# GpSimd waits, and the split of the first normalised tokens moves, in the last attention unit of a transformer layer

## The diff under test

In the last unit GpSimd waits, before pair 4, until VectorE has normalised the first tokens. The low parts of these move from GpSimd to VectorE, behind its gain and offset. ScalarE makes the first high part behind its exponentials of key tile 14 and the three others behind those of tile 15.

```diff
@@ -1108,6 +1108,8 @@
         OP_AT = {(NU - 1, 2 * (KT - 2 + n) + 1) if n < 2 else (NU, (n - 2) * 4 // 3): divmod(n, len(SPLIT))
                  for n in range(TT * len(SPLIT))}
         TURN_AT = {(NU, 2 * (KT - FT + f) + 1): f for f in range(FT)}
+        FIRST_HIGH_AT = {KT - 2: (0,), KT - 1: range(1, FT)}
+        STAND_STILL_AT = 4
 
         def first_use(unit):
 
@@ -1249,6 +1251,9 @@
                     for u in range(BODY):
                         unit = it * BODY + u + 1
                         for j in range(PAIRS):
+                            if unit == NU and j == STAND_STILL_AT:
+
+                                pool.wait_ge(first_norm, TT)
                             if j == LONG:
                                 add_to_group(unit, u, j)
                             else:
@@ -1256,9 +1261,6 @@
                             if j == MULTIPLY_AFTER:
                                 multiply(unit - 1)
                         split_low(unit - 1, u % 2)
-                for f in range(FT):
-                    pool.wait_ge(first_hi, f + 1)
-                    pool.tensor_tensor(first.h[:, 1, f, :], first.hf[:, f, :], first.h[:, 0, f, :], ALU.subtract).then_inc(first_lo, 1)
 
             @block.scalar
             def _(act):
@@ -1282,6 +1284,10 @@
 
                     act.wait_ge(o_stored[par], 32 * (pair + 1))
                     act.activation(ohl[:, par, 0, :], of[:, :], ACT.Copy).then_inc(ohi_ready, 1)
+
+                def first_high(f):
+                    act.wait_ge(first_hf, f + 1)
+                    act.activation(first.h[:, 0, f, :], first.hf[:, f, :], ACT.Copy).then_inc(first_hi, 1)
 
                 for it in range(NBG // 2):
                     for u in range(BODY):
@@ -1305,9 +1311,9 @@
                                 copy_sums(unit - 1)
                             if kt == KT - 2:
                                 split_high(unit - 1, u % 2, it * (BODY // 2) + u // 2)
-                for f in range(FT):
-                    act.wait_ge(first_hf, f + 1)
-                    act.activation(first.h[:, 0, f, :], first.hf[:, f, :], ACT.Copy).then_inc(first_hi, 1)
+                            if unit == NU and kt in FIRST_HIGH_AT:
+                                for f in FIRST_HIGH_AT[kt]:
+                                    first_high(f)
                 copy_outputs(NU)
                 copy_sums(NU)
 
@@ -1387,6 +1393,10 @@
                         dve.wait_ge(first_t, f + 1)
                         dve.tensor_scalar(first.hf[:, f, :], max_ps[:, (f + 1) % RING, :], keep["gain"][:, 1, 0, f:f + 1],
                                           keep["off"][:, 1, 0, f:f + 1], ALU.mult, ALU.add).then_inc(first_hf, 1)
+                    for f in range(FT):
+                        dve.wait_ge(first_hi, f + 1)
+                        dve.tensor_tensor(first.h[:, 1, f, :], first.hf[:, f, :], first.h[:, 0, f, :], ALU.subtract)\
+                           .then_inc(first_lo, 1)
 
 
                 dve.memset(vst[1][:, KT - LAG:, :], 1.0).then_inc(dve_consts, 1)
```

## The computation

```python
def _layer_norm(x, g, b):
    mu = jnp.mean(x, axis=-1, keepdims=True)
    var = jnp.mean(jnp.square(x - mu), axis=-1, keepdims=True)
    return (x - mu) * jax.lax.rsqrt(var + EPS) * g + b

def _ada_norm(x, cond, g, b, w, bw):
    shift, scale = jnp.split(cond @ w + bw, 2, axis=-1)
    return _layer_norm(x, g, b) * (1.0 + scale[:, None, :]) + shift[:, None, :]
...
h = _ada_norm(x, cond, ln1_g, ln1_b, ada1_w, ada1_b)
q, k, v = (_split_heads(h @ w + b) for w, b in ((wq, bq), (wk, bk), (wv, bv)))
q, k = _apply_rotary(q, sin, cos), _apply_rotary(k, sin, cos)
scores = jnp.einsum('bhqd,bhkd->bhqk', q, k) / np.sqrt(HD)
attn = jax.nn.softmax(jnp.where(attn_mask[:, None, None, :], scores, -jnp.inf), axis=-1)
out = jnp.einsum('bhqk,bhkd->bhqd', attn, v)     # then heads side by side again
x = residual + out @ wo + bo
h = _ada_norm(x, cond, ln2_g, ln2_b, ada2_w, ada2_b)
return x + jax.nn.gelu(h @ ff_w1 + ff_b1, approximate=False) @ ff_w2 + ff_b2
```

## Baseline

| what | value |
| --- | --- |
| time, median of 3 runs | 2717.53 us (2717.32 to 2717.93) |
| profiled execution | 2718.24 us, span 2716.2 us |
| PE, DVE, ACT, POOL busy | 97%, 68%, 60%, 65% of the span |
| projection matmul L1457 to the last sums L1514 of the last unit | about 1905 to 1966 us of the span |
| stores `o_hi<-ohl`, `o_lo<-ohl` | 128.0 KB each, 1.9 us from issue to landing |

### Its profile

The page is one execution under the profiler, slowest core; times in us unless marked ns, Lnnn a source line. Parts: engine busy times, 40 slices in busy tenths (PEclk is TensorE's granted clock), DMA queues, the critical chain, the costliest instruction groups (busy, mean ns, idle before and its releaser), DMA issues. The chain is left out here.

```text
span 2716.2 us, 63954 instructions
## 1 busy us (share of the span) xinstructions
PE 2621.3 (97%) x27040; PEld 1163.4 (43%) x27040; DVE 1854.9 (68%) x3073; ACT 1633.2 (60%) x2593; POOL 1754.9 (65%) x903
## 2 busy tenths in 40 slices
PE   5989789999999999999999999999799999999999
PEld 4444333444444444344444344443244444444444
DVE  6878688888888888888888888888532342334231
ACT  2334318888888888888888888888632133213312
POOL 1666538999999999999999999999722120211110
PEclk9999889999999999999999999999899999999999
DMA  6556420111111111111111111110012111201110
GB/s 230 185 177 194 130 84 28 44 30 40 34 29 42 38 32 34 40 32 38 35 35 39 30 36 44 30 51 12 11 55 62 47 32 47 63 16 57 53 32 16
DMA packets 150650, 153.66 MB, mean 57 GB/s; under 512 B 53550, under 2 KB 115374, under 8 KB 149334
## 3 DMA queue, kind: packets, MB, share of 16 engines
q1 hardware_dynamic: 149496, 148.71, 17.8%
q10 hardware_dynamic: 868, 0.86, 0.1%
HBM read 99.16 MB, written 42.76 MB: 52 GB/s over the span
## 5 line engine op out<-in xcount | busy, mean ns | idle before, releaser
L1300 ACT ACTIVATE probs<-st_ps,sc 128x512 f32<-128x512 f32 x2048 | 1268.7, 687 | 259.2 <-PE st_ps L1486 252.6
L1327 DVE TENSOR_REDUCE block_max<-max_ps 128x1 f32<-128x512 f32 x1984 | 1253.6, 684 | 213.7 <-PE max_ps L1416 206.1
L1221 POOL TENSOR_TENSOR psum<-probs 128x1024 f32<-128x1024 f32 x448 | 1056.9, 2389 | 137.8 <-PE l_ps L1514 137.8
L1718 PE MATMUL y_ps<-w,gh 128*128 128x512 f16 x1536 | 332.8, 379 | 0.0
L1799 ACT ACTIVATE gf<-u_ps,b,sc 128x512 f32<-128x512 f32 x128 | 99.5, 778 | 360.3 <-PE u_ps L1708 329.7
L1233 POOL TENSOR_TENSOR psum<-psum,probs 128x1024 f32<-128x1024 f32 x128 | 301.0, 2392 | 0.0
L1776 DVE SCALAR_TENSOR_TENSOR gh<-gf,sc,gh 128x512 f16<-128x512 f32 x128 | 105.6, 830 | 261.1 <-ACT gh L1818 261.1
L1501 PE MATMUL o_ps<-probs,vst 128*32 128x512 f32 x2064 | 269.2, 594 | 0.0
L1501 PE MATMUL o_ps<-probs,values_or_outputs 128*32 128x512 f32 x2048 | 267.6, 592 | 0.0
L1514 PE MATMUL l_ps<-psum,ones 128*32 128x512 f32 x1808 | 236.0, 592 | 2.5 <-POOL psum L1221 2.3
L1718 PEld LDWEIGHTS y_ps<-w,gh 128*128 128x128 f16 x1536 | 150.3, 98 | 181.3
(11 more groups left out here) (157 smaller groups left out, 2785.8 us busy)
## 6 DMA issues: line engine op xcount, KB each, us to landing
keys_or_tokens<-in_L_cond_ff_w SPq DMA_DIRECT2D x16, 1024.0 KB, 7.5
inv_sum<-inverses SPq DMA_DIRECT2D x132, 64.0 KB, 2.0
v<-vt SPq DMA_DIRECT2D x8, 1024.0 KB, 5.8
keys_or_tokens<-in_x SPq DMA_DIRECT2D x8, 1024.0 KB, 8.1
out<-keys_or_tokens SPq DMA_DIRECT2D x7, 1024.0 KB, 4.2
o_hi<-ohl SPq DMA_DIRECT2D x33, 128.0 KB, 1.9
o_lo<-ohl SPq DMA_DIRECT2D x33, 128.0 KB, 1.9
adaw<-in_L_cond_ada_w SPq DMA_DIRECT2D x2, 2048.0 KB, 12.3
```

The costliest lines, as they stand in the source:

```text
L1221: pool.tensor_tensor(psum2[:, slot_of(u, j), heads, :], probs[:, k % NSLOT, heads, :], probs[:, (k + 1) % NSLOT, heads, :], ALU.add).then_ ...
L1300: act.activation(probs[:, kt % NSLOT, hd, :], st_ps[:, n % RING, :], ACT.Exp, scale=keep["sc"][:, C_ALPHA:C_ALPHA + 1]).then_inc(probs_rea ...
L1327: dve.reduce_max(block_max[:, par, j // NQ, j % NQ:j % NQ + 1], max_ps[:, slot, :], AX.X).then_inc(max_used, 1)
L1718: mm = pe.matmul(y_ps[:, t % 2, :], gh[:, gp, m, t * P:(t + 1) * P], keep["w2"][:, wp, m, :], start=n == 0 and m == 0, stop=n == 2 and m = ...
```

## A guess before measuring

VectorE, slowed by GpSimd, bounds the last attention unit, TensorE what precedes it. Feed-forward 8.6 us earlier plus 0.4 us of slow matmuls spared gave 2708.5 us, range 2704.5 to 2712.0.

## Measured

Change in run time: -0.26%.

The changed kernel takes 2712.04 us (median of 13 runs, 2711.29 to 2713.30), beside 2718.59 us of the kernel before in the same runs (13, 2717.32 to 2721.11). The ratio is 0.9974 with a 95% interval of 0.9967 to 0.9981: faster by 0.26%, or 7.1 us (1 minus the ratio, times 2718.59). The profiled execution took 2713.3 us, its span is 2711.3 us.

What follows compares the result with a forecast made beforehand.

Steps and rivals of the forecast that it cites:

- The main cause: Last attention unit: VectorE's 128x4 layer-norm steps take 2.29 us while GpSimd adds, 0.16 us once it idles.
- The first half of the sum: Layer norm of the last attention unit: first tokens normal at 1938.1 instead of 1947.51, 9.4 us earlier, not all kept.
- The tail: End of the last attention unit: GpSimd done at 1959.8, first feed-forward matmul at about 1963.0 instead of 1971.56.
- GpSimd's six adds and its multiply ahead of the tail: GpSimd after its wait, from 1938.2: six adds of 2.34 us each and a multiply of about 1.3 give 1953.5.
- GpSimd's wait for the sums before its last pair: GpSimd near the end of the last unit, after 1953.5: a wait of 0.4 us for the sums.
- last pair and low part of the output: GpSimd's end: two adds 4.7 us, low part 1.2; VectorE's low parts may stretch the last adds by some 0.5.
- end of GpSimd to the first feed-forward matmul: End of the stage: store of the last output, 1.9 us and no longer hidden, then 0.95 us to the matmul.
- The 0.4 us for the slow matmuls: Start of the feed-forward: shorter idle time may spare part of the slow matmuls behind the gap, taken as 0.4 us.
- The forecast's way to a slower kernel: Last unit: exponentials and last adds delayed, VectorE's low parts queue; all 9.4 us given back, 2719 us; slower given 0.03.

## Looking back

### Why the prediction was right, and where its gain was too large

The forecast was 2708.5 us (2704.5 to 2712.0) against 2717.53, 9.0 us faster. The kernel took 2712.04 us beside 2718.59 of the kernel before in the same runs, 7.1 us faster (5.2 to 9.0). The median itself lies 0.04 us above the range, but the kernel before was 1.06 us slower in those runs, too, than in the times that the forecast started from; by the ratio, 0.9974 of 2717.53 is 2710.5, inside the range.

**The main cause is as forecast: GpSimd's adds held VectorE up, and its standing still frees the layer norm of the first tokens.** With GpSimd's wait alone added to the kernel before, the feed-forward began 5.43 us earlier, counted from the last residual of the first tokens; with high and low parts moved but no wait, 0.97 us; with both, 6.51. The steps of 128x4 took 2.29 us beside adds of 2.34 us, 1.2 us when these adds were cut into two of 1.24 us, and 0.16 us with GpSimd still. So such a step waits for the instruction that GpSimd has under way. That is a hold for a whole instruction, not a share of bandwidth: cutting the adds took no work from GpSimd (9.93 us instead of 9.36 for the same sums) and halved the steps all the same. The Trainium skill, page "SBUF — State Buffer", section "SBUF: two separate sides", calls the port pair that VectorE and GpSimd share an exclusive lock, held for the whole instruction, with the other engine blocked; on VectorE's side it concerns instructions with two inputs in SBUF (the on-chip memory that holds the kernel's tiles) or in a mode that uses both pairs of ports. The 2.29, 1.2 and 0.16 us agree.

**The first half of the sum held.** The forecast put the normalised tokens 9.4 us earlier, and they came 9.42 us earlier (25.82 to 16.40 us after the last residual begins). It also said that not all would be kept, since ScalarE's exponentials of the last four key tiles wait for GpSimd's delayed adds. ScalarE waits 4.83 us for the first add of pair 4, TensorE 4.26 us for the exponentials behind it before it makes the scores that precede the first transposes, and so these begin only 5.67 us earlier.

**The tail was sized too small: the feed-forward began 43.36 us after the last residual, where the forecast makes 41.3 (about 1963.0 us of the span, less 1921.69, the last residual's start in the kernel before).** The forecast's own terms add up to 1963.15, so 0.15 us of the difference is its rounding. GpSimd's six adds and its multiply ahead of the tail came 0.17 us shorter than the sum had them. Three terms of the tail came out longer, by 2.06 us together:

| term of the sum | forecast, us | measured, us |
| --- | --- | --- |
| GpSimd's wait for the sums before its last pair | 0.4 | 1.36 |
| last pair and low part of the output | 5.9, and 0.5 for VectorE's low parts beside them | 6.89 |
| end of GpSimd to the first feed-forward matmul | 2.85 | 3.46 |

The first was taken without a row behind it: this wait was 1.11 us in the kernel before, and 1.10 with GpSimd's wait alone added; why it was 1.36 here was not tried. The second was put to the test: with VectorE's low parts left out, the pair took 4.70 us instead of 5.33, the low part of the output 1.18 instead of 1.60, and the feed-forward began 1.26 us earlier. The stretch costs GpSimd's operations 1.05 us, where 0.5 was taken. For the third, the forecast had named the store of the last output, hidden before behind GpSimd's 4.50 us of low parts. In the changed kernel it is issued as soon as GpSimd ends, at 1963.66:

```profile
1963.68 0.34 SPq L1152 DMA_DIRECT2D o_lo<-ohl  x1
```

The store's 1.9 us to landing leave 3.46 - 1.9 = 1.56 us, nearly all of it for the hand-over to the next stage, not the 0.95 read off the kernel before, where the store was not what came last. Thus of the 4.50 us of low parts that leave GpSimd, 3.46 - 0.95 = 2.51 are lost to the store and 1.05 to the stretch, and about 1 us is gained: 0.97 without GpSimd's wait, and 1.08 with it (the feed-forward began 44.44 us after the last residual with the wait alone, 43.36 with both).

**The 0.4 us for the slow matmuls came, though only behind the first gelu.** The forecast took this gain because a shorter idle time of TensorE ahead of the feed-forward might spare part of the slow matmuls that follow. TensorE idled 5.39 us there before and 3.03 after. From the feed-forward's first matmul to the first gelu it took 5.31 us before and 5.32 after, but to the second gelu 8.30 and 7.94, which is 0.36 less. The windows of the two traces (busy time of each engine, then the granted clock) up to the first gelu and behind it, first of the kernel before:

```profile
1971.56:1976.87 5.31, 5.31 (x13) 1.93 (x14) 0.00 (x0) 1.28 (x1) 0.00 (x0) 0.50 0.31 102
1976.87:1982.18 5.31, 5.31 (x24) 2.32 (x23) 0.75 (x1) 2.16 (x3) 0.00 (x0) 0.94 0.95 288
```

and then of the changed kernel:

```profile
1967.12:1972.44 5.32, 5.32 (x13) 1.93 (x14) 0.00 (x0) 1.11 (x2) 0.00 (x0) 0.51 0.45 143
1972.44:1977.76 5.32, 5.32 (x26) 2.44 (x25) 0.75 (x1) 2.27 (x4) 0.00 (x0) 1.00 0.95 255
```

The granted clock is 0.50 and 0.51, the 1.2 GHz level, in the first window of both. In the second it is 0.94 before and 1.00, the 2.4 GHz level throughout, after: it rose a little sooner. That this comes from the shorter idle time fits the other profiles but was not tried by itself. After 5.40 and 5.39 us idle (GpSimd's wait alone, and the halved adds) the second gelu came 8.26 us after the first matmul, after 3.10 us idle (high and low parts moved, no wait) 8.06. In the profile without VectorE's low parts, after 2.92 us idle, the clock rose already within the first window (0.74 over 5.28 us), and the first gelu came after 4.13 us.

**The forecast's way to a slower kernel, in which the later adds and VectorE's low parts give back all 9.4 us, was right in kind only.** The later adds did give back 3.75 of the 9.42 us, and VectorE's low parts did queue beside GpSimd's last operations: four of them took 7.78 us. But these cost only about 1 us of the end: they finish at 1964.20, beside the store.

### What to carry to other kernels

When tiny VectorE steps last as long as a GpSimd instruction, read GpSimd's timeline beside them: letting GpSimd stand for 3.74 us brought the end of a serial layer norm forward by 9.42 us here. Ask then what waits for the engine that stands; here the exponentials gave 3.75 us back. Work that is moved off an engine at the end of a stage brings only what is left over the next thing to end: 4.50 us moved, about 1 us gained, because a store lay just beneath, and because the moved work stretched GpSimd's last operations by 1.05 us.

### What was not expected of the hardware

A long VectorE operation does not always get its turn after one GpSimd instruction. In the kernel before, the four 128x512 bias adds with which VectorE begins its work for the first tokens took 19.45 us; the shortest record is 0.68 us, the longest 15.47. That one, the first, began at 1888.96, while GpSimd was still in the unit before, and ended at 1904.43: it outlasted every instruction that GpSimd then ran, until GpSimd fell idle at 1903.88. The source view of that line (durations are minimum, median and maximum in ns):

```profile
L1373 DVE TENSOR_TENSOR keys_or_tokens<-keys_or_tokens,row_bias x4: 676/1764/15471, 1889.0 to 1905.6; 128x512 f32<-128x512 f32 x4
```

The 128x4 steps got in after each single add, this one did not, and it took 15.46 to 15.59 us in the other five profiles too; why was not tried. VectorE's low parts in the changed kernel stand in between, at 0.68 to 2.88 us each:

```profile
L1398 DVE TENSOR_TENSOR queries_or_h<-values_or_outputs,queries_or_h x4: 681/2229/2876, 1956.4 to 1962.6; 128x512 f16<-128x512 f32 x4
```

The hold also works the other way: beside them GpSimd's last two adds took 5.33 us instead of 4.70. And what is held depends on the operation: VectorE's residual, which reads one operand from PSUM (the memory that TensorE writes its sums to), took 0.75 us in all six profiles, each time while GpSimd was adding; the four batch-norm statistics behind it, each with one input in SBUF, took 2.47 us together in all six, beside adds from start to end.
